# A router product with the gate's weights stationary and the tokens streaming

## The edit

The high and the low half of the gate's weights become one stationary tile `gws` of 64 columns. It meets the 512 tokens of a quarter as moving data, the high half first and then the low half, for each of the two chunks of features: four matmuls in place of 24, with 64 x 512 as result. Rows 0 to 31 come from the weights' high half and rows 32 to 63 from the low half. ScalarE copies the bank to `lgt`, TensorE turns it in four pieces (`gate_turn`) into a further bank (`gt`), and VectorE adds the two halves of each token into `sg`. Four product terms are now summed where there were three. The four `gt` uses join the bank order, and the sigmoid's exponential moves behind one of ScalarE's copies.

```diff
--- before.py
+++ after.py
@@ -170,7 +170,9 @@
             sth = sb("sth", [P, 2, CH], where=pro)
             shh, shl = sb("shh", [P, 2, CH], F32R, where=pro), sb("shl", [P, 2, CH], F32R, where=pro)
             swh, swl = sb("swh", [P, 3, KC * FS], F32R, where=pro), sb("swl", [P, 3, KC * FS], F32R, where=pro)
-            gwh, gwl = sb("gwh", [P, KC, EXPERTS], F32R, where=pro), sb("gwl", [P, KC, EXPERTS], F32R, where=pro)
+
+            gws = sb("gws", [P, KC, 2 * EXPERTS], F32R, where=pro)
+            lgt = sb("lgt", [2 * EXPERTS, CH], where=pro)
             st = sb("st", [P, 2 * NG, GT, 6], where=pro)
 
             mv = sb("mv", [P, 2 * NG, GT, 2], where=pro)
@@ -228,11 +230,11 @@
 
         pro_uses = [
             ("xt", 0, 0), ("xt", 0, 1), ("zt", 0, 0), ("zt", 0, 1), ("xt", 1, 0), ("g", 0, 0), ("xt", 1, 1), ("u", 0, 0),
-            ("g", 0, 1), ("gate", 0), ("zt", 1, 0), ("zt", 1, 1), ("u", 0, 1), ("xt", 2, 0), ("gate", 1), ("xt", 2, 1),
-            ("u", 1, 0), ("g", 1, 0), ("g", 1, 1), ("d", 0, 0), ("d", 0, 1), ("u", 1, 1), ("gate", 2), ("g", 2, 0),
-            ("zt", 2, 0), ("xt", 3, 0), ("g", 2, 1), ("xt", 3, 1), ("u", 2, 0), ("zt", 2, 1), ("u", 2, 1), ("d", 1, 0),
+            ("g", 0, 1), ("gate", 0), ("zt", 1, 0), ("zt", 1, 1), ("u", 0, 1), ("xt", 2, 0), ("gt", 0), ("gate", 1), ("xt", 2, 1),
+            ("gt", 1), ("u", 1, 0), ("g", 1, 0), ("g", 1, 1), ("d", 0, 0), ("d", 0, 1), ("u", 1, 1), ("gate", 2), ("g", 2, 0),
+            ("zt", 2, 0), ("xt", 3, 0), ("g", 2, 1), ("xt", 3, 1), ("gt", 2), ("u", 2, 0), ("zt", 2, 1), ("u", 2, 1), ("d", 1, 0),
             ("d", 1, 1), ("g", 3, 0), ("g", 3, 1), ("d", 2, 0), ("d", 2, 1), ("u", 3, 0), ("u", 3, 1), ("zt", 3, 0),
-            ("zt", 3, 1), ("gate", 3), ("d", 3, 0), ("d", 3, 1)]
+            ("zt", 3, 1), ("gate", 3), ("d", 3, 0), ("gt", 3), ("d", 3, 1)]
         order = {u: i for i, u in enumerate(pro_uses)}
 
         def pbank(*u):
@@ -321,12 +323,18 @@
                 for k in range(KC):
                     pe.wait_ge(*freed("xt", q, k))
                 pe.wait_ge(gwl_ready, 1)
-                bank = popen("gate", q)
+                bank = popen("gate", q)[0:2 * EXPERTS, :]
+                for k in range(KC):
+                    pe.matmul(bank, gws[:, k, :], xnh[q % 2][:, k, :], start=(k == 0), stop=False)
+                    ins = pe.matmul(bank, gws[:, k, :], xnl[q % 2][:, k, :], start=False, stop=(k == KC - 1))
+                ins.then_inc(pro_done, 1)
+
+            def gate_turn(q):
+                pe.wait_ge(*freed("gate", q))
+                bank = popen("gt", q)
                 for i in range(GT):
-                    for k in range(KC):
-                        ins = three(pe, bank[:, i * EXPERTS:(i + 1) * EXPERTS],
-                                    (xnh[q % 2][:, k, i * P:(i + 1) * P], xnl[q % 2][:, k, i * P:(i + 1) * P]),
-                                    (gwh[:, k, :], gwl[:, k, :]), k == 0, k == KC - 1)
+                    ins = pe.transpose(bank[:, 2 * i * EXPERTS:2 * (i + 1) * EXPERTS], lgt[:, i * P:(i + 1) * P],
+                                       ident[0:2 * EXPERTS, 0:2 * EXPERTS])
                 ins.then_inc(pro_done, 1)
 
             def shared(q, f, s):
@@ -517,10 +525,12 @@
             turn_z(1, 1)
             shared(0, 1, 1)
             turn_x(2, 0)
+            gate_turn(0)
             gate(1)
             turn_x(2, 1)
             project(0, 2)
             project(0, 3)
+            gate_turn(1)
             shared(1, 0, 1)
             shared(1, 0, 0)
             values(0, 0)
@@ -537,6 +547,7 @@
             turn_x(3, 0)
             shared(2, 1, 0)
             turn_x(3, 1)
+            gate_turn(2)
             shared(2, 0, 1)
             turn_z(2, 1)
             shared(2, 1, 1)
@@ -553,6 +564,7 @@
             gate(3)
             values(0, 3)
             down(3, 0)
+            gate_turn(3)
             down(3, 1)
             pe.wait_ge(maskb_ready, 1)
 
@@ -815,7 +827,7 @@
 
             def gate_w():
                 act.wait_ge(small_in, 64)
-                act.activation(gwh[:, :, :], gw[:, :, :], ACT.Copy).then_inc(gwh_ready, 1)
+                act.activation(gws[:, :, 0:EXPERTS], gw[:, :, :], ACT.Copy).then_inc(gwh_ready, 1)
 
             def x_hi(q, k):
                 bank = drop("xt", q, k)
@@ -848,8 +860,9 @@
 
             def logits(q):
                 bank = drop("gate", q)
-                act.activation(sg[:, q * GT:(q + 1) * GT, :].rearrange("p a b -> p (a b)"), bank[:, 0:GT * EXPERTS],
-                               ACT.Copy).then_inc(pfree("gate", q), 1)
+                if q:
+                    act.wait_ge(pro_done, pcount("gt", q - 1))
+                act.activation(lgt[:, :], bank[0:2 * EXPERTS, :], ACT.Copy).then_inc(pfree("gate", q), 1)
 
             def shared_tanh(q, f):
                 bank = drop("g", q, f)
@@ -946,9 +959,9 @@
             logits(3)
             z_hi(3, 1)
             v_hi(act, 0, 3)
-            act.wait_ge(*freed("gate", 3))
+            shared_out(3, 0)
+            act.wait_ge(*freed("gt", 3))
             act.activation(sg[:, :, :], sg[:, :, :], ACT.Exp, scale=-1.0).then_inc(sg_ready, 1)
-            shared_out(3, 0)
             shared_out(3, 1)
 
             def exps(n, t):
@@ -1143,7 +1156,8 @@
 
             def gate_w():
                 dve.wait_ge(gwh_ready, 1)
-                dve.tensor_tensor(gwl[:, :, :], gw[:, :, :], gwh[:, :, :].bitcast(F32), ALU.subtract).then_inc(gwl_ready, 1)
+                dve.tensor_tensor(gws[:, :, EXPERTS:2 * EXPERTS], gw[:, :, :], gws[:, :, 0:EXPERTS].bitcast(F32),
+                                  ALU.subtract).then_inc(gwl_ready, 1)
 
             def shared_w(i):
                 dve.wait_ge(swh_ready, i + 1)
@@ -1152,6 +1166,11 @@
             def biases_q():
                 dve.wait_ge(small_in, 64)
                 dve.tensor_scalar(bqs[:, :], bias[:, 0:HEADS], SCALE, None, ALU.mult).then_inc(bqs_ready, 1)
+
+            def logits(q):
+                dve.wait_ge(pro_done, pcount("gt", q))
+                bank = pbank("gt", q)[:, 0:2 * GT * EXPERTS].rearrange("p (i s e) -> p i e s", s=2, e=EXPERTS)
+                dve.tensor_reduce(sg[:, q * GT:(q + 1) * GT, :], bank, AX.X, ALU.add).then_inc(pfree("gt", q), 1)
 
             def shared_g(q, f):
                 dve.wait_ge(tanh_ready, 2 * q + f + 1)
@@ -1203,10 +1222,12 @@
             wqk_lo(dve, 1)
             shared_lo(0, 0)
             x_lo(2, 1)
+            logits(0)
             shared_lo(0, 1)
             shared_g(1, 0)
             shared_u(1, 0)
             shared_g(1, 1)
+            logits(1)
             rope_lo(dve, 0, 2)
             stats(2, 1)
             shared_u(1, 1)
@@ -1224,6 +1245,7 @@
             shared_u(2, 0)
             x_lo(3, 1)
             wo_lo(dve, 1)
+            logits(2)
             shared_u(2, 1)
             shared_lo(2, 0)
             shared_lo(2, 1)
@@ -1238,6 +1260,7 @@
             z_lo(3, 0)
             shared_lo(3, 1)
             v_lo(dve, 0, 3)
+            logits(3)
             z_lo(3, 1)
             for p in range(2):
                 dve.wait_ge(rows_out[p], 32)
```

## The program it belongs to

```python
xn = layernorm(x)                         # 2 x 1024 tokens, 256 features
x = x + attention(xn) + ffn(xn)           # 16 heads of 128, causal
# inside ffn:
logits = xn @ gate_w.T                    # 2048 tokens x 32 experts
scores = sigmoid(logits)                  # then groups, top 4, weights, dispatch
out = moe(xn, top4, weights) + silu(xn @ shared_gate) * (xn @ shared_up) @ shared_down
```

## Baseline

| | kernel before |
|---|---|
| median of three runs | 1086.73 us |
| the profiled execution's own time | 1089.67 us |
| its span | 1087.8 us |
| TensorE busy (matmul) | 1046.8 us, 96% |
| VectorE busy | 719.7 us, 66% |
| ScalarE busy | 658.6 us, 61% |
| GpSimd busy | 749.5 us, 69% |
| granted TensorE clock | 0.998 |

### Profiler output for the unedited kernel

One profiled execution on the slowest core, in us unless ns is written; L12 is line 12 of the kernel. 1 busy time (PEld: TensorE's weight loads), 2 busy tenths in 40 slices (PEclk: granted clock), 3 DMA queues, 4 the chain that ended last, 5 costly groups with the idle time before them and its releaser, 6 DMA issues.

```text
span 1087.8 us, 19027 instructions
## 1 busy us (share of the span) xinstructions
PE 1046.8 (96%) x6738; PEld 917.8 (84%) x6738; DVE 719.7 (66%) x1489; ACT 658.6 (61%) x1448; POOL 749.5 (69%) x654
## 2 busy tenths in 40 slices
PE   3999999999999999999999999999999999999996
PEld 3888888888878888888988888898888889888885
DVE  5867778778778766656665565666566556656575
ACT  3577656666665656656665566666556666656552
POOL 3826776767766575768678687867867877685751
PEclk9999999999999999999999999999999999999999
DMA  6221416212121211223332232332223232222112
GB/s 231 59 64 39 117 40 116 60 28 48 43 58 35 54 41 39 59 69 73 87 93 48 67 80 69 96 81 70 64 65 98 61 84 55 72 64 48 41 59 97
DMA packets 51629, 75.43 MB, mean 69 GB/s; under 512 B 12240, under 2 KB 29008, under 8 KB 51408
## 3 DMA queue, kind: packets, MB, share of 16 engines
q1 hardware_dynamic: 46144, 67.66, 23.7%
q0 software_dynamic: 5392, 6.56, 4.1%
HBM read 33.94 MB, written 10.90 MB: 41 GB/s over the span
## 4 chain that ended last, share of the span: by engine, by line
PE 79%; POOL 8%; DVE 4%; DMA 3%; ACT 3%; issue 2%; SPq 0%; DVEq 0%; POOLq 0%; ACTq 0%
PE ps L285 22%; PE ps L287 21%; PE ps L286 21%; PE ps L409 10%; PE ps L470 2%; DMA qs<-qb 2%; POOL qs L1526 2%; POOL qb L1529 2%; POOL qb L1525 2%; PE ps L399 1%; PE ps L482 1%; DMA fin_y<-token_sum 1%; DVE acc L1421 1%; POOL q_l L1073 1%; DVE nmax L1388 1%
## 5 line engine op out<-in xcount | busy, mean ns | idle before, releaser
L1525 POOL TENSOR_TENSOR qb<-qb,k_sb 128x512 f32<-128x512 f32 x128 | 170.9, 1336 | 236.3 <-DMA qs<-qb 235.9
L1388 DVE TENSOR_REDUCE nmax<-ps 128x1 f32<-128x128 f32 (+7 forms) x256 | 191.0, 752 | 63.9 <-PE ps L399 63.6
L959 ACT ACTIVATE prob<-ps,nmax 128x128 f32<-128x128 f32 (+7 forms) x256 | 190.3, 743 | 61.9 <-DVE nmax L1388 61.1
L970 ACT ACTIVATE ptd_h<-ps 128x128 fp32r<-128x128 f32 (+3 forms) x256 | 108.7, 436 | 191.1 <-PE ps L409 190.6
L1397 DVE TENSOR_TENSOR ptd_l<-ps,ptd_h 128x128 fp32r<-128x128 f32 (+3 forms) x256 | 124.6, 487 | 84.3 <-ACT ptd_h L970 81.4
L1529 POOL TENSOR_TENSOR qb<-qb,qs 128x512 f32<-128x512 f32 x128 | 165.8, 1295 | 19.0 <-POOL qs L1526 1.0
L409 PE MATMUL ps<-k_sb,prob 128*128 128x128 f32 x1152 | 172.7, 274 | 6.2 <-DVE ptr_l L1397 3.9
L1526 POOL TENSOR_TENSOR qs<-qs,k_sb 128x512 f32<-128x512 f32 x128 | 172.9, 1351 | 0.0
L409 PEld LDWEIGHTS ps<-k_sb,prob 128*128 128x128 f32 x1152 | 132.8, 141 | 18.5 <-issue 7.3
L285 PE MATMUL ps<-k_h,q_h 128*128 128x512 f32 (+3 forms) x384 | 140.9, 367 | 4.1 <-ACT prob L959 3.6
L1421 DVE SCALAR_TENSOR_TENSOR acc<-ps,rinv,acc 128x256 f32<-128x256 f32 x256 | 111.1, 476 | 33.9 <-PE ps L287 33.9
(11 more groups left out here) (175 smaller groups left out, 2668.5 us busy)
## 6 DMA issues: line engine op xcount, KB each, us to landing
qs<-qb SPq DMA_DIRECT2D x256, 128.0 KB
ew<-epack SPq DMA_DIRECT2D x16, 768.0 KB, 4.3
rqk<-wqk SPq DMA_DIRECT2D x16, 256.0 KB, 3.0
xt<-x SPq DMA_DIRECT2D x4, 512.0 KB, 5.0
rv<-wvp SPq DMA_DIRECT2D x8, 256.0 KB, 3.3
ro<-wop SPq DMA_DIRECT2D x16, 128.0 KB, 2.3
token_table<-xn SPq DMA_DIRECT2D x4, 512.0 KB, 4.7
token_sum<-token_table SPq DMA_DIRECT2D x1, 2048.0 KB, 9.1
```

The lines of the kernel that those rows point to most:

```text
L959: act.activation(prob[:, t % 2, 0:w], score[t % 2][:, 0:w], ACT.Exp, bias=nmax[:, t:t + 1], accum_out=rsum[:, t:t + 1]).then_inc(exp_done, 1)
L970: act.activation(turned(0, t, j0, w), src, ACT.Copy).then_inc(pth_done, 1)
L1388: dve.tensor_reduce(nmax[:, t:t + 1], score[t % 2][:, 0:(t + 1) * P], AX.X, ALU.max, negate=True).then_inc(max_done, 1)
L1525: pool.tensor_tensor(qb[:, i, :], qb[:, i, :], cos_sb[:, c], ALU.mult).then_inc(rope_a, 1)
```

## A guess before measuring

TensorE's fixed order in the opening 88 us was taken to bound the kernel: 8.0 - 1.6 - 0.7 + 0.55 + 0.7 - 1.05 = +5.9 us, taken as 5.6. Forecast 1092.3 us, range 1088.5 to 1094.5.

## Measured

The kernel now needs 0.86% more time.

The change makes the kernel slower. The median went from 1088.89 us (1086.23 to 1090.1, six runs) to 1096.89 us (1095.74 to 1098.83, six runs); the ratio is 1.0086, with a 95% interval of 1.0073 to 1.0099, which is 9.4 us of 1088.9. The range of the prediction, 1088.5 to 1094.5, doesn't hold it. The profiled execution has a span of 1093.9 us against 1087.8.

The account below looks back on a forecast made before the run.

Parts of the forecast that it names:

- the gain of the fourth quarter: Last quarter of the opening 88 us on TensorE: the shorter router product gives 1.05 us net.
- Small gross gain: Router products on TensorE: a quarter costs 1.0 + 0.55 us instead of 2.6; four quarters give back 4.2 us.
- The wait of the tokens' turn for u(0, 1): Turn (2, 1), ahead of the K/Q projections, waits for VectorE's release at 42.53 + 0.67 us; projections begin near 43.4, not 39.26.
- the first stall: TensorE's wait at turn (2, 1) for the bank of u(0, 1); the first two quarters' won time is lost in it.
- The chain to the shared product and the down product: Second gate turn waits for ScalarE until near 48.8 us; shared product +6.1; first down product waits 1.9 more on VectorE, +8.0.
- The third turn and the bank wait behind it: Third quarter on TensorE: the third turn of the logits adds 0.55 us and one more bank wait 0.7.
- From the loop's entry to the time: TensorE's opening loss moves the whole attention loop behind it: sum +5.9 us, taken as 5.6 as waits may overlap.
- The way to the other side: Stalls fit into slack counted as work, last two quarters' gain stands: about 1084.5 us; faster by over 0.2% had 0.07.

## Afterwards

### Why the prediction was right in its direction and too small

**The main cause.** The change made the kernel slower, by 8.0 us between medians and 9.4 by the ratio. The time was lost because four more uses were put into a ring of four PSUM banks that TensorE takes in a fixed order, so later operations asked for banks whose release stood far back in the queues of VectorE and ScalarE. With these bank uses alone, beside the old router product, the kernel took 1102.35 us (ratio 1.013); with the whole change but these uses, the turned logits going back into their own product's bank and the turns and adding operations moved accordingly, it took 1089.95 us (ratio 1.001). The change as made took 1096.89 us, 1.0086.

**What failed.** The prediction added up a loop entry 5.9 us late; it came 10.4 us late. Two terms of that sum failed: the clock behind the waits, which it put at nothing and which was worth 2.9 us up to the third quarter, and the gain of the fourth quarter, which it put at 1.05 us and which was a loss of 0.6. Part of the miss in the time is the base: the 1092.3 us were 5.6 on a median of 1086.73 us of three runs, and with six runs the kernel before has 1088.89. Of the 4.6 us between 1092.3 and 1096.89, 2.2 are that and 2.4 the loss itself. With the range moved up by 2.2 us it would end at 1096.7, still below the result.

**Small gross gain: right.** The prediction held that 24 narrow matmuls take 2.6 us and four wide ones 1.0. The wide ones take 0.91 us (65.24 to 66.15). The third turn of the logits made the stretch from the tokens' turn to the next shared product 0.57 us longer (72.61 to 73.53, before 64.71 to 65.06), against 0.55 forecast.

**The wait of the tokens' turn for u(0, 1): right.** The turn (2, 1), TensorE's transpose of half of the third quarter's tokens, takes over the bank of u(0, 1), a product of the shared expert, which VectorE frees late. It was forecast that the first stall moves the projections from 39.3 to about 43.4 us. They started at 42.66, behind a wait of 5.43 us. With the turn moved behind the projections, and nothing else, they started at 37.09 and the kernel took 1094.22 us, ratio 1.0046.

**The chain to the shared product and the down product: right within 1 us.** For the next shared product a start at 49.4 us was forecast, and it started at 50.36; for the first down product 8.0 us later than before, and it started at 58.00 against 49.00, 9.0 later. The large waits were those named: 2.48 us for ScalarE's copy of the logits, 1.84 us for the adding operation in VectorE's queue. A wait of 0.52 us ahead of the shared product, for the first adding operation, was not named. Behind the first stall the twelve matmuls of the projections, partly at the lower clock, took about 1 us more than before, which made up for their start 0.7 us ahead of the forecast.

**The clock: left out, the largest missing term.** The sum priced every matmul at the full clock. At the transpose of z(2, 0) in the third quarter it came to +5.7 us: 8.0 at the down product, less 1.6 for the third quarter's shorter product and 0.7 for an idle stretch used up. Measured were 70.36 - 62.40 = +8.0. The granted clock was 0.50 from 38.5 to 45.3 and from 59.0 to 62.4 us. When the waits were filled with 28 matmuls whose results are overwritten, it stayed at 1.00 there, and the same transpose started at 67.49, +5.1. So the lower clock was worth 2.9 us up to there. The waits that the forecast named came; what a wait does to the work behind it was not in it. How much of this reaches the time wasn't shown: the kernel with the filled waits entered the loop 1.0 us earlier than the changed kernel and took 1096.78 us, the interval of its ratio, 1.0046 to 1.0082, overlaps that of the changed kernel, and the clock fell at another place, from 93.2 to 96.6 us.

**The net gain of the fourth quarter: wrong.** The prediction gave it -1.05 us. In the profile the last router product starts 9.8 us later than before (90.23 against 80.39) and the loop 10.4 us later: +0.6, a miss of 1.6 us. The down product there needs `shl`, the low half that VectorE computes, and `shl` was done 4.27 us behind the start of the router product in both kernels. The old product and the values product behind it filled that time almost exactly, so nothing waited; behind the shorter product TensorE waited 1.74 us. So the gain turned into a wait, and the added turn of the logits was left as a cost. The wait also stands in the kernel without the extra bank uses (1.5 us) and is missing in the one that has these uses beside the old product. It doesn't depend on the banks. In the first two quarters the gain was lost in waits too, as forecast.

**The third turn and the bank wait behind it: right, a little small.** 1.25 us were forecast, about 1.9 came, most of it the turn of the logits with 0.57 us and a wait of 1.1 us for the bank of x(3, 1), the fourth quarter's tokens, where 0.7 was forecast.

**From the loop's entry to the time: assumed, and not exact.** The three misses, 2.3 at the transpose of z(2, 0), 0.6 up to the last router product and 1.6 behind it, make 4.5 us, and the entry came 10.4 us late instead of 5.9. The prediction took the loop to carry all of it on. The timed loss is 8.0 us between medians and 9.4 by the ratio; between the profiles it is 6.1, about 2 less than between the medians, only because of which executions were profiled (spans of 1087.8 and 1093.9 us, against medians of 1087.0 and 1095.0). What the loop does give back helped the forecast by luck: 4.5 us missing at the entry became 2.4 to 3.8 in the timed loss. The cause of what the loop gives back stays open.

**The way to the other side** was that the stalls fit into slack. It didn't come about: TensorE had waited 2.0 us in all between 26 and 90 us before (1.1 + 0.7 + 0.2), and 13.6 ahead of the loop after the change (5.4 + 2.5 + 2.4 + 1.7 + 1.1 + 0.5).

### What to carry to other kernels

An engine that works through a ring of buffers in a fixed order is sensitive to each new use, however small: list for every later use whose release it now waits for, and how deep that release stands in the other engine's queue. The Trainium skill, page "Perfetto Trace Analysis", section "Matmuls", advises that independent groups rotate through different banks so that emptying one overlaps the next; the traces agree only where the release comes in time, since two adding operations of 0.4 us, late in VectorE's queue, held up TensorE for 2.4 us (0.52 and 1.84). Where it can be done, let new data go back into a bank that its own chain has emptied. Give the work behind a long forecast wait a price at the lower clock too. And before a shorter product is counted as a gain, look at when the next thing that TensorE needs will be ready.

### What the runs showed of the hardware that was not expected

- Filling waits of 5.43 and 2.48 us with 28 matmuls whose results nobody reads made the shared product behind them start 1.4 us earlier and the transpose of z(2, 0) 2.9 us earlier, with the granted clock at 1.00 instead of 0.50. The time stayed (1096.78 against 1096.89 us).
- The granted clock also fell where TensorE had not waited. In the second profile of the kernel before it was 0.51 from 33.5 to 37.0 us, and the 3.50 us ahead were busy for 3.50 us, mostly with the 24 matmuls of 32 columns of the first router product; the second stretch, 40.40 to 43.80 us, follows the second router product (36.66 to 39.47) in the same way. The Trainium skill, page "TensorE: Matmul & The Clock Gate", section "What's actually happening", gives the lower clock to an array that has been idle; this trace differs, as no idle time stands ahead of either stretch. Whether an execution meets this varies: the first profile of the same kernel shows 1.00 there.
- A stretch at the lower clock need not cost its share: 6.9 us of it in that profile moved the loop's entry by 0.6 us, and in it TensorE shows none of the waits of 1.1, 0.7 and 0.2 us of the first profile: slower work stood in their place.
